# Single maxima tiles around the value products of three attentions, and layer norms that go block by block

**Profiler page.** The page is one execution under the profiler, slowest core; times in us unless marked ns, Lnnn a source line. Parts: engine busy times, 40 slices in busy tenths (PEclk is TensorE's granted clock), DMA queues, the critical chain, the costliest instruction groups (busy, mean ns, idle before and its releaser), DMA issues. The chain is left out here.

```text
span 5569.5 us, 69605 instructions
## 1 busy us (share of the span) xinstructions
PE 4462.3 (80%) x25718; PEld 1816.0 (33%) x25730; DVE 3676.7 (66%) x5304; ACT 2187.3 (39%) x3298; POOL 1734.6 (31%) x1087
## 2 busy tenths in 40 slices
PE   5898996647999878778999899988993777667775
PEld 2232332213222337322222222224442444344442
DVE  6887887665776140346777577733234999899995
ACT  1676774202566212434555455521112333233331
POOL 0000000110000000004565456630003888788882
PEclk7999998868899989988999899988996888787777
DMA  3111010002100003241020202021014000000000
GB/s 124 26 28 29 12 28 24 0 13 63 27 11 12 17 4 121 103 134 42 20 50 20 50 20 50 20 76 39 0 53 89 9 9 9 6 8 9 9 6 20
DMA packets 198897, 193.42 MB, mean 35 GB/s; under 512 B 66603, under 2 KB 170475, under 8 KB 197944
## 3 DMA queue, kind: packets, MB, share of 16 engines
q1 hardware_dynamic: 198584, 189.25, 12.9%
HBM read 122.71 MB, written 59.89 MB: 33 GB/s over the span
## 5 line engine op out<-in xcount | busy, mean ns | idle before, releaser
L1100 ACT ACTIVATE a2e_st<-ps,fp_cols 128x512 f32<-128x512 f32 (+1 forms) x832 | 546.6, 685 | 555.0 <-PE ps L977 554.9
L791 DVE TENSOR_REDUCE a2mx_part<-ps 128x1 f32<-128x512 f32 x1088 | 580.9, 569 | 237.6 <-PE ps L773 235.0
L909 POOL TENSOR_TENSOR a2acc<-a2acc,a2e_st 128x1536 f32<-128x1536 f32 (+1 forms) x176 | 618.9, 3517 | 327.1 <-ACT a2e_st L1100 324.9
L2137 ACT ACTIVATE e_heads<-ps 128x1024 f32<-128x1024 f32 (+1 forms) x416 | 403.0, 1020 | 778.4 <-PE ps L2093 778.4
L2190 POOL TENSOR_TENSOR sum_a<-e_heads 128x1024 f32<-128x1024 f32 (+1 forms) x208 | 489.2, 2352 | 613.4 <-ACT e_heads L2137 612.4
L2194 POOL TENSOR_TENSOR sum_a<-sum_a 128x512 f32<-128x512 f32 (+5 forms) x624 | 508.9, 816 | 48.9
L2082 PE MATMUL ps<-q_heads,k_heads 96*128 96x128 bf16 (+1 forms) x3328 | 309.8, 251 | 257.7 <-ACT e_heads L2137 171.4
L977 PE MATMUL ps<-a2q_st,a2k_st 128*128 128x512 f16 (+3 forms) x1664 | 494.3, 383 | 14.5 <-issue 9.6
L791 DVE TENSOR_REDUCE a0mx_part<-ps 128x1 f32<-128x512 f32 (+1 forms) x816 | 429.0, 566 | 94.8 <-PE ps L773 88.1
L2173 DVE TENSOR_TENSOR e_heads<-e_heads,ps 128x2048 f32<-128x2048 f32 (+1 forms) x208 | 475.6, 2287 | 7.2
L1002 PE MATMUL ps<-a2e_st,a2v_st 128*64 128x512 f32 (+1 forms) x1664 | 450.2, 620 | 0.0
(11 more groups left out here) (367 smaller groups left out, 6573.1 us busy)
## 6 DMA issues: line engine op xcount, KB each, us to landing
w<-in_L_ffn_w SPq DMA_DIRECT2D x16, 1024.0 KB, 7.4
a2q_st<-scr_q SPq DMA_DIRECT2D x54, 256.0 KB, 4.8
a2k_st<-scr_k SPq DMA_DIRECT2D x15, 800.5 KB, 11.9
a2v_st<-scr_v SPq DMA_DIRECT2D x5, 1664.0 KB, 17.8
scr_k<-k_part SPq DMA_DIRECT2D x32, 256.0 KB, 2.4
scr_q<-q_part SPq DMA_DIRECT2D x32, 256.0 KB, 2.4
scr_o<-a2on SPq DMA_DIRECT2D x32, 256.0 KB, 2.2
attended<-scr_o SPq DMA_DIRECT2D x4, 2048.0 KB, 20.1
```

What stands on the lines that cost most here:

```text
L791: last = dve.tensor_reduce(to, src, AX.X, ALU.max)
L909: eng.tensor_tensor(a, first, e_st[0:kw, t % E_SLOTS, heads_, :], ALU.add).then_inc(mine, 1)
L1100: last = act.activation(to, src, ACT.Exp, scale=exp_scale[0:kw, :])
L2137: act.activation(e_st[0:kw, u % E_SLOTS, HP * half:HP * half + HP, :], half_unit(u, half), ACT.Exp).then_inc(exp_done, 1)
```

**Old kernel.**

- median of 3 runs: 5571.57 us (5570.72 to 5572.89)
- the profiled execution: 5571.33 us, span 5569.5 us
- TensorE matmul (PE) busy: 4462.3 us, 80%
- VectorE (DVE) busy: 3676.7 us, 66%
- ScalarE (ACT) busy: 2187.3 us, 39%
- GpSimd (POOL) busy: 1734.6 us, 31%
- mean granted TensorE clock: 0.885 of full

**Task.**

```python
def _layernorm(x, axis=-1, eps=1e-05):
    m = jnp.mean(x, axis=axis, keepdims=True)
    v = jnp.var(x, axis=axis, keepdims=True)
    return (x - m) / jnp.sqrt(v + eps)
...
    # the softmax of the first three attentions, for 16, 8 and 16 heads of 16, 32 and 64 features
    a = jax.nn.softmax(e, axis=-1)
    O = jnp.einsum('bhmn,bhnd->bhmd', a, V)
...
    x = x + jnp.tanh(g_xattn[0]) * _L0_xattn_ref(_layernorm(x, axis=-1), ctx_1024, ctx_1024, mask_BxS2_ik0, ...)
    x = x + jnp.tanh(g_ffn[0]) * _L0_ffn_ref(_layernorm(x, axis=-1), ...)
...
    return x
```

**Modification.** In `attention` each of the two or three places for maxima tiles now takes a single one. One follows every score tile directly, ahead of the value products, and another follows the value products (and the last score tile). Before, one, two, two and one maxima tiles stood at the end of the four turns. The number for each key tile, six, stays as it was in these three attentions. In `layer_norm` the four token blocks go through mean, centring, square, variance, root, reciprocal, spreading and scaling as a pipeline with two buffers; the variance of a block is laid on 4 x 32 partitions of 128 columns, and gain and shift move from VectorE to ScalarE.

```diff
+class BlockNorm:
+    SEMS = ("mean_ready", "centered", "squared", "var_ready", "std_ready", "rstd_ready", "spread", "scaled", "shifted")
+    MEAN, VAR, SPREAD = 0, 2, 4
+    def __init__(self, nc, held, src, dst, gain=None, shift=None):
+        self.src, self.dst, self.gain, self.shift = src, dst, gain, shift
+        self.sq = tile(nc, held, "ln_sq", [P, 2, DC, TW])
+        self.std = tile(nc, held, "ln_std", [P, 2, P])
+        self.rstd = tile(nc, held, "ln_rstd", [P, 2, P])
+    def cols(self, b):
+        return slice(b * TW, (b + 1) * TW)
+    def both(self, t):
+        return t.rearrange("p (c t) -> p c t", c=1).to_broadcast([P, DC, TW])
+    def mean(self, pe, C, sems, b):
+        mean_ready, centered, *_ = sems
+        if b >= 2:
+            pe.wait_ge(centered, b - 1)
+        for c in range(DC):
+            last = pe.matmul(C.bank(self.MEAN + b % 2), C.mean_w[:, :], self.src[:, c, self.cols(b)],
+                             start=c == 0, stop=c == DC - 1)
+        last.then_inc(mean_ready, 1)
+    def variance(self, pe, C, sems, b):
+        _, _, squared, var_ready, std_ready, *_ = sems
+        pe.wait_ge(squared, b + 1)
+        if b >= 2:
+            pe.wait_ge(std_ready, b - 1)
+        for c in range(DC):
+            for j in range(TW // P):
+                last = pe.matmul(C.ps[32 * j:32 * j + 32, self.VAR + b % 2, 0:P], C.mean_w[:, 0:32],
+                                 self.sq[:, b % 2, c, j * P:(j + 1) * P], start=c == 0, stop=c == DC - 1)
+        last.then_inc(var_ready, 1)
+    def spread_out(self, pe, C, sems, b):
+        rstd_ready, spread, scaled = sems[5:8]
+        pe.wait_ge(rstd_ready, b + 1)
+        if b >= 2:
+            pe.wait_ge(scaled, b - 1)
+        for j in range(TW // P):
+            last = pe.matmul(C.ps[:, self.SPREAD + b % 2, j * P:(j + 1) * P], C.pick_block[:, j, :], self.rstd[:, b % 2, :],
+                             start=j == 0, stop=j == TW // P - 1, skip_group_check=True)
+        last.then_inc(spread, 1)
+    def center(self, dve, C, sems, b):
+        mean_ready, centered, *_ = sems
+        dve.wait_ge(mean_ready, b + 1)
+        dve.tensor_tensor(self.dst[:, :, self.cols(b)], self.src[:, :, self.cols(b)],
+                          self.both(C.bank(self.MEAN + b % 2)), ALU.subtract).then_inc(centered, 1)
+    def invert(self, dve, sems, b):
+        std_ready, rstd_ready, spread = sems[4:7]
+        dve.wait_ge(std_ready, b + 1)
+        if b >= 2:
+            dve.wait_ge(spread, b - 1)
+        dve.reciprocal(self.rstd[:, b % 2, :], self.std[:, b % 2, :]).then_inc(rstd_ready, 1)
+    def scale(self, dve, C, sems, b):
+        centered, squared, spread, scaled = sems[1], sems[2], sems[6], sems[7]
+        x = self.dst[:, :, self.cols(b)]
+        dve.wait_ge(centered, b + 1)
+        dve.wait_ge(squared, b + 1)
+        dve.wait_ge(spread, b + 1)
+        dve.tensor_tensor(x, x, self.both(C.bank(self.SPREAD + b % 2)), ALU.mult).then_inc(scaled, 1)
+    def square(self, act, sems, b):
+        _, centered, squared, var_ready, *_ = sems
+        act.wait_ge(centered, b + 1)
+        if b >= 2:
+            act.wait_ge(var_ready, b - 1)
+        act.activation(self.sq[:, b % 2, :, :], self.dst[:, :, self.cols(b)], ACT.Square).then_inc(squared, 1)
+    def root(self, act, C, sems, b):
+        var_ready, std_ready, rstd_ready = sems[3:6]
+        act.wait_ge(var_ready, b + 1)
+        if b >= 2:
+            act.wait_ge(rstd_ready, b - 1)
+        act.activation(self.std[:, b % 2, :], C.ps[:, self.VAR + b % 2, 0:P], ACT.Sqrt, bias=C.eps[:, :]).then_inc(std_ready, 1)
+    def apply_gain(self, act, sems, b):
+        scaled, shifted = sems[7:9]
+        act.wait_ge(scaled, b + 1)
+        for c in range(DC):
+            x = self.dst[:, c, self.cols(b)]
+            act.activation(x, x, ACT.Identity, scale=self.gain[:, c:c + 1], bias=self.shift[:, c:c + 1]).then_inc(shifted, 1)
...
 
             @block.tensor
             def _(pe):
+                N.mean(pe, C, sems, 0)
+                N.mean(pe, C, sems, 1)
                 for b in range(TB):
+                    N.variance(pe, C, sems, b)
+                    if b + 2 < TB:
+                        N.mean(pe, C, sems, b + 2)
+                    if b:
+                        N.spread_out(pe, C, sems, b - 1)
+                N.spread_out(pe, C, sems, TB - 1)
 
             @block.vector
             def _(dve):
+                N.center(dve, C, sems, 0)
+                N.center(dve, C, sems, 1)
                 for b in range(TB):
+                    N.invert(dve, sems, b)
+                    if b + 2 < TB:
+                        N.center(dve, C, sems, b + 2)
+                    if b:
+                        N.scale(dve, C, sems, b - 1)
+                N.scale(dve, C, sems, TB - 1)
 
             @block.scalar
             def _(act):
+                N.square(act, sems, 0)
+                N.square(act, sems, 1)
                 for b in range(TB):
+                    N.root(act, C, sems, b)
+                    if b + 2 < TB:
+                        N.square(act, sems, b + 2)
+                    if gain is not None and b:
+                        N.apply_gain(act, sems, b - 1)
+                if gain is not None:
+                    N.apply_gain(act, sems, TB - 1)
 
 
 def load(nc, *pairs):
@@ -705,7 +780,6 @@
     Q_SLOTS = 4
...
-    PER_TILE = (1, 2, 2, 1)
     PIECES = {1: {2: 0}, 2: {2: 0, 3: 1}, 3: {1: 0, 2: 1, 3: 2}}[taken]
     TURN_AT = 11
     RECIPS = 4
@@ -1026,6 +1100,12 @@
                         pe.matmul(C.bank(SPREAD), pick[:, 0, :], o_sb[:, 0, :], start=True, stop=True).then_inc(spread, 1)
 
 
+                def maximum_tile(s, n, ahead):
+
+                    if n < ahead:
+                        scores_for_max(pe, s + 1, s, *divmod(n, KC), smax_done, smax_ready)
+                    return n + 1
+
                 spread_at = {1: 0} if spreads == 1 else {7: 0, 9: 1} if spreads else {}
                 for s in range(STEPS):
                     ahead = UNITS * KC if s + 1 in ahead_of else 0
@@ -1045,6 +1125,7 @@
                                 pe.wait_ge(kv0_in, 16 * (n_prod + 1))
                         for j in range(HG):
                             scores(s, kt, j)
+                            next_one = maximum_tile(s, next_one, ahead)
                             if j in PIECES and kt:
                                 values(s, kt - 1, PIECES[j])
                             elif j in PIECES and s:
@@ -1054,10 +1135,8 @@
                             if j == 3 and s and kt in spread_at:
                                 spread_sums(s - 1, spread_at[kt])
 
-                            for _ in range(PER_TILE[j]):
-                                if next_one < ahead:
-                                    scores_for_max(pe, s + 1, s, *divmod(next_one, KC), smax_done, smax_ready)
-                                    next_one += 1
+                            if j in PIECES or j == 3:
+                                next_one = maximum_tile(s, next_one, ahead)
                             if kt == TURN_AT and j == 0 and s + 1 in ahead_of:
                                 turn_maxima(pe, s, m_step, mT_ready)
```

More of the change, by code:

```diff
@@ L141, in layer_norm @@
 def layer_norm(nc, C, src, dst, gain=None, shift=None, loads=()):
     with ExitStack() as held:
[L145 to L151, removed]
+        N = BlockNorm(nc, held, src, dst, gain, shift)
@@ L153, in layer_norm @@
+        with phase(nc, "weights_in", *BlockNorm.SEMS) as (block, weights_in, *sems):
             if loads:
@@ L200, in _ @@
+                    if b + 2 < TB:
[3 more added lines that the diff above has]
+                N.scale(dve, C, sems, TB - 1)
             @block.scalar
             def _(act):
+                N.square(act, sems, 0)
+                N.square(act, sems, 1)
                 for b in range(TB):
-                    act.wait_ge(centered, b + 1)
-                    t = slice(b * TW, (b + 1) * TW)
-                    act.activation(sq[:, :, t], dst[:, :, t], ACT.Square).then_inc(squared, 1)
@@ L206, in _ @@
-                act.wait_ge(var_ready, 1)
-                act.activation(std[:, :], C.bank(VAR), ACT.Sqrt, bias=C.eps[:, :]).then_inc(std_ready, 1)
+                    N.root(act, C, sems, b)
[5 more added lines that the diff above has]
+                    N.apply_gain(act, sems, TB - 1)
 def load(nc, *pairs):
```

**Forecast.** In attention 2 neither engine is full: TensorE and VectorE hold each other up over maxima tiles paired into two banks. Savings of 40 (attention 2) + 15 (attentions 0, 1) + 10 (norms) = 65 us, shaded to 55, give 5516 us, range 5445 to 5575.

**Outcome.** Change in run time: -1.5%.

The changed kernel takes 5487.32 us (median, 5486.06 to 5488.65) against 5571.15 us for the kernel before in the same comparison. The ratio is 0.985, with an interval of 0.9833 to 0.9867, so 83.8 us or 1.5% are gone. The mean granted TensorE clock is 0.883 in the profiled execution, against 0.885 before, so a faster clock is not the reason.

What follows compares the result with a forecast made beforehand.

Steps and rivals of the forecast that it cites:

- No work is removed from the attentions: All attentions: six maxima tiles for a key tile stay, 0.686 us of VectorE each at full width; they are only spaced.
- Attention 2: 0.30 us for a blocked pair: Attention 2: free pair 0.61 us, blocked 0.91; one blocked in each of 171 key tiles, 51 us, 40 recovered.
- the discount of 11 us for VectorE's additions: Attention 2: only 40 of the 51 us taken as recovered, since VectorE also adds there.
- Attentions 0 and 1: 15 us: Attentions 0 and 1: three banks, near VectorE's own pace; attention 0 shows 17.4 + 5.9 us of waits; 15 us for both.
- Near VectorE's own pace: Attentions 0 and 1: claimed to run near VectorE's own pace with three banks; 15 us gain counted for both.
- The layer norms: 10 us: Eight layer norms: block by block, root wait and reciprocal hide; 1 us each, 1 more where gain leaves VectorE, about 10 us.
- The strongest way to be slower: Attention 2: a maxima tile holds value products and next scores, 0.30 us in 171 key tiles; about 5625 us; slower 0.13.
- The shading of the sum from 65 to 55 us: Whole kernel: the summed gain of 40 + 15 + 10 = 65 us was lowered to 55, giving 5516 us.

**Why the prediction was right, and which of its terms were mis-sized.**

The main cause of the 83.8 us is that in attention 2 two maxima tiles no longer stand together between two score tiles. TensorE and VectorE hand these tiles to each other through two PSUM banks. In the trace before, the second tile of that pair was held up in each of 178 cases, 67 us in all, since VectorE hadn't emptied a bank; the other pair, behind the longer value product, found its banks free. With the new order alone and the old layer norms the kernel took 5499.49 us, 71.1 us less than before, and attention 2 fell from 1218.1 to 1155.0 us with the same number of matmuls and reductions. Where the tiles go matters too: with the two tiles of the last two turns together again the kernel took 5595.11 us when they stood ahead of the value product and 5729.48 us when they stood behind it. In the second of these, attention 2 took 171 us longer than in the changed kernel: about 60 us were waits at the tiles that follow a pair, and 54 us were waits for the result of a VectorE operation that GpSimd had held up. A kernel that takes apart only the pair between the two scores was not run, so it stays open whether the other pair had to go.

The prediction of 5516 us, with a range of 5445 to 5575, held in direction and range. Point by point:

- **No work is removed from the attentions; the gain is in waits.** Right. VectorE's reductions of the wide tiles of attention 2 took 535.9 us before and 541.8 us after; its wait in front of them fell from 184.8 to 161.5 us, and TensorE's open wait for a bank from 45.5 to 14.7 us.
- **Attention 2: 0.30 us for a blocked pair in each of 171 key tiles, 51 us, of which 40 would come back.** The mechanism and the count were right: 178 pairs were blocked, one in a key tile. The term was too small: 62.8 us came back. The price of 0.30 us holds for a pair of two wide tiles; the 82 pairs that begin with a short tile of 65 columns cost 0.47 us each, because a free one takes only 0.04 us. And the discount of 11 us for VectorE's additions, which no row had sized, was wrong: of the 67 us all but a few came back.
- **Attentions 0 and 1: 15 us, since they have three banks and run near VectorE's pace.** 9.4 us came (2.2 and 7.2). That their third bank keeps the gain small was shown by giving them two: the new order was then worth 25.6 and 17.9 us over the old one. "Near VectorE's own pace" was too simple. VectorE's reductions of its wide tiles take about the same time on two banks (401 us against 397), and attention 0 takes 900.1 us there even in the new order, 115 us more than on three. One pair is left in each of its key tiles with maxima, behind the last score, and makes 36 of these 115 us.
- **The layer norms: 10 us, 1 us in each and 1 more where the gain leaves VectorE.** The sum was near (12.2 us between the kernel with the attention part alone and the changed one, though the former's runs lie up to 6 us to either side of their median), its parts were not. In the traces, from first matmul to last write, the five norms without gain took 120.0 us before and 103.9 us after, 3.2 us less each on average; the three with gain 80.8 and 78.1, 0.9 us less each. The gain had been 2.60 us on VectorE. On ScalarE it takes 4 x 1.52 = 6.08 us, and it stands in front of the next block's root. The timeline of the first norm with gain, before (VectorE) and after:

```profile
1876.50 2.60 DVE L197 TENSOR_SCALAR hT<-hT,ln_vectors 128x2048 f32<-128x2048 f32 x2
```

```profile
1852.41 1.52 ACT L231 ACTIVATE hT<-hT,ln_vectors 128x512 f32<-128x512 f32 x2
...
1853.84 0.35 ACT L224 ACTIVATE ln_std<-ps,eps 128x128 f32<-128x128 f32 x1
...
1854.22 0.95 DVE L202 RECIPROCAL ln_rstd<-ln_std 128x128 f32<-128x128 f32 x1 [1.84 <-ACT ln_std L224]
```

  VectorE stands still for 1.84 us until the root is through. The norms' own gain by the traces is 120.0 + 80.8 - 103.9 - 78.1 = 18.8 us, of which 12.2 show in the whole. The stretch from the seventh norm to the eighth took between 1733 and 1742 us in the seven profiles, 1733.0 before and 1737.3 after the change; why it differs was not tried.
- **The strongest way to be slower: a maxima tile ahead of the value products holds them when its bank is full.** The danger is real, but came with two such tiles: with both ahead, attention 2 took 1224.4 us, 69 us more than with one. With one tile ahead, a maxima tile behind a score started only 0.01 us later in the mean than before the change, 7 us over 687 tiles.
- **The shading of the sum from 65 to 55 us** went the wrong way. No row had called for it.

The Trainium skill, Perfetto Trace Analysis, section Optimization Strategy, says that the same gap repeating on the engine that should be saturated can mean that there isn't enough SBUF or PSUM for the next tile. The runs here agree: under the new order attention 0 lost 115 us and attention 1 46 us when one of their three banks was taken away. On two banks the new order was 25.6 and 17.9 us faster than the old one, so the order made part of that good.

**What to carry to other kernels.**

Where one engine fills a small ring of buffers and another drains it, look at which fills find the ring full, and spread those between the other work of the filling engine. Here the pair between two short scores was held each time and the pair behind a longer value product was not, and a pair also made the next single tiles wait. Sum the time from one matmul's start to the next, since the idle column of TensorE showed only 45.5 us of open wait where 63 us could be had. Before moving work to an engine that looks idle, see what stands behind it in that engine's order: by the trace, the gain of a norm on ScalarE delayed the next root.

**What the runs showed of the hardware.**

An addition of VectorE that starts while GpSimd adds does not run beside it. The timeline of attention 2 before:

```profile
2544.25 3.43 POOL L909 TENSOR_TENSOR a2acc<-a2acc,a2e_st 128x1536 f32<-128x1536 f32 x1 [1.76 <-ACT a2e_st L1100]
...
2547.25 0.98 DVE L909 TENSOR_TENSOR a2acc<-a2acc,a2e_st 128x512 f32<-128x512 f32 x1
```

GpSimd ends at 2547.68, and VectorE 0.55 us later, at 2548.23. By starts and ends in the trace, 102 of the 192 additions of VectorE before the change, and 88 after, started while one of GpSimd's ran, and in the median they ended 0.55 us behind it, whenever they had started. With both maxima tiles of the last two turns behind the value product one of 192 started so late. Another 28 started 0.05 us after GpSimd's and were through in 0.63 us, while GpSimd's took 3.96 us in place of 3.43: the one that was held there was GpSimd. None of the additions of VectorE to the running sum took over 0.69 us in that kernel:

```profile
L983 DVE TENSOR_TENSOR a2acc<-a2acc,a2e_st x176: 627/681/693, 2598.6 to 3839.5; 128x512 f32<-128x512 f32 x160, 65x512 f32<-65x512 f32 x16
```

The three numbers are the shortest, the median and the longest in ns; before the change the longest was 2894. The Trainium skill, GPSIMD Engine Reference, section Specifications, has GpSimd's SBUF interfaces as shared with VectorE, with contention for VectorE instructions that have two SBUF inputs, as these have; the trace agrees, by the 0.55 us after GpSimd's end.

In the kernel with both tiles behind, a scaling of 128x16 maxima on VectorE was held in place of the additions. In each of 16 steps it started 0.48 us after GpSimd's addition, took 2.97 us and ended 0.03 us behind it; in the changed kernel it starts about 0.5 us or more ahead of GpSimd's next addition and takes 0.17 us.

The mean full-width addition of VectorE fell from 989 to 908 ns with the change, 160 x 0.081 = 13 us of VectorE's time in attention 2, which may be a part of the 62.8 us; that was not tried by itself.

The variance of a block, cut into 16 passes over 128 columns in four groups of 32 output partitions, took 0.64 us in the last norm. A pass over 512 columns took 7.10 / 16 = 0.44 us there before, at the same granted clock of 1.00 of full (2.4 GHz), so 16 passes over 128 columns one after another would be 16 x 0.44 / 4 = 1.8 us by that, an estimate. So the groups must have run beside each other in part.
